# Attention pooling over 2,048 users: only the used mask rows travel, and in three late bursts ScalarE and GpSimd take the fourth bank of the pooling

## The edit

The mask tensor holds 48 rows (12 for each 32-row tile) in place of 128; each of its three pieces is loaded by four transfers of 12 rows, into a buffer that VectorE first sets to zero, and the pieces come behind chunks 6, 10 and 14 in place of 5, 10 and 16. In bursts 28, 29 and 30 VectorE leaves out the two users of the fourth bank. ScalarE copies that bank to SBUF, GpSimd multiplies the copy by the behaviours, and ScalarE sums each user's product by a copy with accumulation. TensorE then also waits for ScalarE's copy before it writes the banks again, and both stores of the output wait for the sums.

```diff
--- before.py
+++ after.py
@@ -28,11 +28,12 @@
 
 MASK_PIECES = ((0, 4), (4, 10), (10, GROUPS))
 MASK_AT_STEP = (5, 20, 44)
-MASK_AFTER = (5, 10, 16)
+MASK_AFTER = (6, 10, 14)
 
 
 PARTS = 3
 PART_ROWS = CHUNK
+USED_ROWS = PARTS * PART_ROWS
 
 
 
@@ -92,6 +93,15 @@
 
 LAST_COUPLE = CHUNKS // 2 - 1
 BURSTS = USERS // BURST
+
+
+HELPED = (28, 29, 30)
+HELPED_TILE = TILES - 1
+
+
+def pooled_by_vector(bursts):
+
+    return BURST * bursts - PAIR * sum(q < bursts for q in HELPED)
 
 
 def users_of(burst, tile):
@@ -172,6 +182,8 @@
         part2 = sb("part2", [128, L], bf16)
         parts = sb("parts", [128, PARTS_BUF, L], bf16)
         pooled_sb = sb("pooled_sb", [128, USERS])
+        copied = sb("copied", [128, 2, PAIR * L])
+        product = sb("product", [128, 2, PAIR, L])
 
         bank = [ctx.enter_context(nc.psum_tensor(f"bank{i}", [128, 512], fp32)) for i in range(8)]
         z1_ps, z2_ps, wide_ps, score_ps = bank[0:2], bank[2], bank[3:7], bank[7][:, 0:L]
@@ -189,6 +201,7 @@
         in_mask = [sem(f"in_mask{p}") for p in range(len(MASK_PIECES))]
         x_in = [sem(f"x_in{k}") for k in range(XBUF)]
         zeroed = sem("zeroed")
+        mask_zeroed = sem("mask_zeroed")
         idle_set = sem("idle_set")
         warmed = sem("warmed")
         w1_mixed = sem("w1_mixed")
@@ -221,6 +234,9 @@
         parts_done = sem("parts_done")
         wide_mm = sem("wide_mm")
         pooled = sem("pooled")
+        copy_done = sem("copy_done")
+        product_done = sem("product_done")
+        summed = sem("summed")
         stored = sem("stored")
 
         block = ctx.enter_context(nc.Block())
@@ -248,8 +264,10 @@
 
             def load_masks(p):
                 first, end = MASK_PIECES[p]
-                sp.dma_start(valid_i[:, first:end, :].rearrange("p g l -> p (g l)"),
-                             masks[:, first * L:end * L]).then_inc(in_mask[p], 16)
+                sp.wait_ge(mask_zeroed, p + 1)
+                for c in range(TILES):
+                    sp.dma_start(valid_i[TILE * c:TILE * c + USED_ROWS, first:end, :].rearrange("p g l -> p (g l)"),
+                                 masks[USED_ROWS * c:USED_ROWS * (c + 1), first * L:end * L]).then_inc(in_mask[p], 16)
 
             for i in range(CHUNKS):
                 load_x(i)
@@ -261,9 +279,11 @@
                     load_masks(MASK_AFTER.index(i))
 
             most = USERS - BLOCK
-            sp.wait_ge(pooled, most)
+            sp.wait_ge(pooled, pooled_by_vector(most // BURST))
+            sp.wait_ge(summed, PAIR * sum(q < most // BURST for q in HELPED))
             sp.dma_start(outT[:, 0:most], pooled_sb[:, 0:most]).then_inc(stored, 16)
-            sp.wait_ge(pooled, USERS)
+            sp.wait_ge(pooled, pooled_by_vector(BURSTS))
+            sp.wait_ge(summed, PAIR * len(HELPED))
             sp.dma_start(outT[:, most:USERS], pooled_sb[:, most:USERS]).then_inc(stored, 16)
             sp.wait_ge(stored, 32)
 
@@ -303,8 +323,23 @@
                 nc.gpsimd.tensor_tensor(wx[:, i % WBUF, :, :], wx_raw[:, i % 2, :, :],
                                         w_xbc[:, :].rearrange("p (a h) -> p a h", a=1).broadcast_to([128, CHUNK, H1]),
                                         ALU.add).then_inc(wx_ready, 1)
+            def multiply(n):
+
+                first = users_of(HELPED[n], HELPED_TILE)[0]
+                pool.wait_ge(copy_done, n + 1)
+                if n >= 2:
+
+                    pool.wait_ge(summed, PAIR * (n - 1))
+                nc.gpsimd.tensor_tensor(product[:, n % 2, :, :].rearrange("p m l -> p (m l)"),
+                                        xs[:, (first // CHUNK) % XBUF, first % CHUNK:first % CHUNK + PAIR, :].rearrange("p m l -> p (m l)"),
+                                        copied[:, n % 2, :], ALU.mult).then_inc(product_done, 1)
+
             for g in range((CHUNKS - 1 - SPLIT_LAG) // BATCH + 1, GROUPS):
                 split_weights(g)
+                if g == GROUPS - 2:
+                    multiply(0)
+            for n in range(1, len(HELPED)):
+                multiply(n)
 
         @block.scalar
         def _(act):
@@ -330,6 +365,14 @@
                     act.wait_ge(rest_done, g)
                 nc.scalar.activation(e[:, :], masked[:, :], ACT.Exp, bias=top[:, :], scale=-1.0,
                                      accum_out=e_sum[:, :]).then_inc(e_done, 1)
+
+            def sum_pair(n):
+
+                act.wait_ge(wide_mm, HELPED[n] + 1)
+                nc.scalar.activation(copied[:, n % 2, :], wide_of(HELPED[n])[HELPED_TILE][:, 0:PAIR * L], ACT.Copy).then_inc(copy_done, 1)
+                act.wait_ge(product_done, n + 1)
+                for m, u in enumerate(users_of(HELPED[n], HELPED_TILE)):
+                    nc.scalar.activation(product[:, n % 2, m, :], product[:, n % 2, m, :], ACT.Copy, accum_out=pooled_sb[:, u:u + 1]).then_inc(summed, 1)
 
             for i in range(STEPS):
                 if "X" in PLAN[i]:
@@ -351,6 +394,8 @@
                     second_tanh(couple, m)
                 if "x" in PLAN[i]:
                     exponentials(counted(i, "x"))
+            for n in range(len(HELPED)):
+                sum_pair(n)
 
         @block.vector
         def _(dve):
@@ -394,10 +439,13 @@
                     nc.vector.tensor_scalar(bias1[:, j, NEAR:CHUNKS], far_ps[:, j * (CHUNKS - NEAR):(j + 1) * (CHUNKS - NEAR)],
                                             b1_cols[j], 0.5, ALU.add, ALU.mult).then_inc(far_set, 1)
 
+            for first, end in MASK_PIECES:
+                nc.vector.memset(valid_i[:, first:end, :], 0).then_inc(mask_zeroed, 1)
+
             def set_penalty(p):
 
                 first, end = MASK_PIECES[p]
-                dve.wait_ge(in_mask[p], 16)
+                dve.wait_ge(in_mask[p], 16 * TILES)
                 nc.vector.tensor_scalar(penalty[:, first:end, :], valid_i[:, first:end, :], 0, PENALTY,
                                         ALU.is_equal, ALU.mult).then_inc(penalty_set, 1)
 
@@ -428,6 +476,8 @@
 
                 dve.wait_ge(wide_mm, q + 1)
                 for c in range(TILES):
+                    if q in HELPED and c == HELPED_TILE:
+                        continue
                     for m, u in enumerate(users_of(q, c)):
                         nc.vector.scalar_tensor_tensor(x_of(u), x_of(u), 1.0, wide_of(q)[c][:, m * L:(m + 1) * L],
                                                        ALU.mult, ALU.mult,
@@ -517,7 +567,9 @@
                     pe.wait_ge(far_set, CHUNK)
                 elif q < BURSTS - 1:
 
-                    pe.wait_ge(pooled, BURST * q)
+                    pe.wait_ge(pooled, pooled_by_vector(q))
+                    if q - 1 in HELPED:
+                        pe.wait_ge(copy_done, HELPED.index(q - 1) + 1)
                 for m in range(PAIR):
                     row = PAIR * pair + m
                     for c in range(TILES):
@@ -645,15 +697,15 @@
     later[H2, C_W3B3] = b3[0]
     per_core = []
     for c in range(CORES):
-        rows = np.zeros((128, GROUPS, L), np.int32)
+        rows = np.zeros((TILES * USED_ROWS, GROUPS, L), np.int32)
         for g in range(GROUPS):
             for k in range(BATCH):
                 for t in range(PARTS):
-                    at = TILE * k + PART_ROWS * t
+                    at = USED_ROWS * k + PART_ROWS * t
                     rows[at:at + CHUNK, g] = masks[c, g * BATCH + k]
         q = queries[c].T
         mine = dict(xT=behaviors[c].transpose(0, 2, 1), early=np.concatenate([q[:, 0:Q_NEAR], w1, b1_cols], axis=1), mid=mid,
-                    masks=rows.reshape(128, GROUPS * L), later=np.concatenate([q[:, Q_NEAR:], later[:, C_PICK:]], axis=1))
+                    masks=rows.reshape(TILES * USED_ROWS, GROUPS * L), later=np.concatenate([q[:, Q_NEAR:], later[:, C_PICK:]], axis=1))
         per_core.append({f"in_{name}": np.ascontiguousarray(mine[name]) for name in _ORDER})
 
     nc = bacc.Bacc("TRN2", target_bir_lowering=False, num_devices=1)
```

## The computation

```python
# per user: queries (128), user_behaviors (200, 128), masks (200) of 0 or 1
q = jnp.broadcast_to(queries[:, None, :], (B, L, twoD))
feats = jnp.concatenate([q, user_behaviors, q - user_behaviors, q * user_behaviors], axis=-1)
h = jax.nn.sigmoid(jnp.einsum('blf,fh->blh', feats, w1) + b1)      # 512 -> 80
h = jax.nn.sigmoid(jnp.einsum('blh,hk->blk', h, w2) + b2)          # 80 -> 40
scores = jnp.einsum('blk,ko->blo', h, w3) + b3                     # 40 -> 1
scores = jnp.where((masks != 0)[:, :, None], scores, NEG_LARGE)
attn = jax.nn.softmax(scores, axis=1)
return jnp.sum(attn * user_behaviors, axis=1)
```

## The kernel as it stood

| | before |
|---|---|
| time, median of 3 runs | 163.39 us (163.22 to 163.84) |
| the profiled execution's own time | 162.73 us |
| its span on the slowest core | 160.9 us (all cores 159.7 to 160.9) |
| PE (TensorE matmul) busy | 142.8 us, 89% |
| ACT (ScalarE) busy | 124.5 us, 77% |
| POOL (GpSimd) busy | 121.0 us, 75% |
| DVE (VectorE) busy | 107.0 us, 66% |
| chain that ended last | PE 83%, DVE 7%, DMA 5%, issue 2% |
| DMA | 28.90 MB, mean 180 GB/s |

### Profiler output for the unedited kernel

How to read it: one execution, slowest core, us unless ns; L and a number is a source line. 1 busy time by engine, 2 the same in 40 slices (tenths; PEclk the granted TensorE clock), 3 DMA queues, 4 the chain that set the end, 5 groups by cost and what they waited for, 6 DMA issues and landing times.

```text
span 160.9 us, 6940 instructions; the slowest of 8 cores (159.7 to 160.9 us)
## 1 busy us (share of the span) xinstructions
PE 142.8 (89%) x2664; PEld 82.8 (51%) x2664; DVE 107.0 (66%) x624; ACT 124.5 (77%) x354; POOL 121.0 (75%) x162
## 2 busy tenths in 40 slices
PE   7589969999999999999999999999999999996020
PEld 3267645656555556555555555565555565541010
DVE  6611530686867867676767676978677676767985
ACT  3179759898989888889889898989898888894000
POOL 1999739869797999898988989899989898502300
PEclk9999999999999999999999999999999999999955
DMA  5999998689876777787867767677667771000000
GB/s 126 216 295 317 319 319 240 192 258 294 222 205 196 196 168 208 183 204 198 205 200 191 192 185 198 177 204 208 200 193 193 198 199 39 4 8 0 0 31 2
DMA packets 10401, 28.90 MB, mean 180 GB/s; under 512 B 1280, under 2 KB 1792, under 8 KB 10368
## 3 DMA queue, kind: packets, MB, share of 16 engines
q1 hardware_dynamic: 10368, 28.46, 63.9%
HBM read 28.33 MB, written 0.13 MB: 177 GB/s over the span
## 4 chain that ended last, share of the span: by engine, by line
PE 83%; DVE 7%; DMA 5%; issue 2%; ACT 1%; SPq 1%; ACTq 0%; DVEq 0%
PE bank L474 42%; PE bank L492 29%; PE bank L507 7%; DVE xs L432 6%; PE bank L524 5%; DMA xs<-in_xT 5%; ACT t L347 1%; SPq L247 1%; PE bank L533 0%; ACT bank L331 0%; ACT t L322 0%; DVE part L419 0%; SPq L257 0%; DVE rest L424 0%; SPq L238 0%
## 5 line engine op out<-in xcount | busy, mean ns | idle before, releaser
L347 ACT ACTIVATE t<-bank,bias 128x200 f32<-128x200 f32 x256 | 88.6, 429 | 11.6 <-PE bank L474 7.7
L474 PE MATMUL bank<-xs,wx 128*32 128x200 f32 (+1 forms) x1536 | 83.1, 334 | 4.2 <-DMA xs<-in_xT 1.9
L432 DVE SCALAR_TENSOR_TENSOR xs<-xs,bank 128x200 f32<-128x200 f32 x256 | 74.8, 357 | 16.7 <-PE bank L524 16.7
L474 PEld LDWEIGHTS bank<-xs,wx 128*32 128x32 f32 (+1 forms) x1536 | 53.8, 105 | 41.4 <-issue 26.8
L303 POOL TENSOR_TENSOR wx<-wx_raw,w_xbc 128x320 f32<-128x320 f32 x63 | 56.0, 888 | 5.8 <-PE bank L474 0.9
L492 PE MATMUL bank<-t,w_all 128*9 128x400 f32 (+1 forms) x512 | 57.3, 501 | 0.2 <-ACT t L347 0.2
L322 ACT ACTIVATE t<-bank 128x400 f32<-128x400 f32 x64 | 32.9, 513 | 10.5 <-PE bank L492 10.5
L293 POOL TENSOR_TENSOR wx_raw<-early_sb,later_sb 128x320 f32<-128x320 f32 x48 | 34.6, 721 | 0.0
L275 POOL TENSOR_SCALAR part<-rest,later_sb 128x200 bf16<-128x200 f32 x16 | 12.5, 783 | 21.6 <-DVE rest L424 21.5
L432 DVE DVE_READ_ACCUMULATOR xs<-xs,bank 128x1 f32 x256 | 21.0, 82 | 0.0
L492 PEld LDWEIGHTS bank<-t,w_all 128*9 128x9 f32 (+1 forms) x512 | 14.5, 99 | 7.6 <-issue 5.0
(11 more groups left out here) (35 smaller groups left out, 26.0 us busy)
## 6 DMA issues: line engine op xcount, KB each, us to landing
xs<-in_xT SPq DMA_DIRECT2D x64, 400.0 KB, 4.1
valid_i<-in_masks SPq DMA_DIRECT2D x2, 600.0 KB, 8.7
valid_i<-in_masks SPq DMA_DIRECT2D x1, 400.0 KB, 11.2
early_sb<-in_early SPq DMA_DIRECT2D x1, 194.0 KB, 2.6
later_sb<-in_later SPq DMA_DIRECT2D x1, 148.5 KB, 8.4
mid_sb<-in_mid SPq DMA_DIRECT2D x1, 120.0 KB, 6.2
out<-pooled_sb SPq DMA_DIRECT2D x1, 120.0 KB, 1.7
out<-pooled_sb SPq DMA_DIRECT2D x1, 8.0 KB, 1.5
```

What stands on the lines that cost most here:

```text
L347: last = nc.scalar.activation(t1[:, i % T1BUF, j, :], z1_ps[n][:, m * L:(m + 1) * L], ACT.Tanh, bias=bias1[:, j, i:i + 1], scale=0.5)
L432: nc.vector.scalar_tensor_tensor(x_of(u), x_of(u), 1.0, wide_of(q)[c][:, m * L:(m + 1) * L], ALU.mult, ALU.mult, accum_out=pooled_sb[:, u: ...
L474: last = nc.tensor.matmul(z1_ps[n][at:at + units, m * L:(m + 1) * L], wx[:, i % WBUF, j, h:h + units], x_of(i * CHUNK + j), start=True, st ...
```

## Timing with the edit

Change in run time: -0.81%.

The changed kernel took 162.56 us in the median of 20 runs (161.43 to 181.1), the kernel before in the same comparison 163.63 us (162.39 to 183.37). The ratio is 0.9919, with a 95% interval of 0.9898 to 0.9940: 163.63 x 0.0081 = 1.3 us faster. The profiled execution took 162.28 us, its slowest core 160.5 us. (The medians are of all runs, while the ratios leave out disturbed ones such as those above 180 us, and the profile of the whole change's second comparison, which is of one, is not read.)

A forecast was written before the change was run, and what follows sets the result against it. TensorE was taken to set the pace up to about 146 us, then VectorE's pooling until 159.07 us. The sum was 163.39 - 1.5 - 0.1, about 161.8 us, with 160.9 to 162.6 us as range.

The forecast's parts named there:

- The tail: Bursts 28 to 30: VectorE drops six users, 6 x 0.284 = 1.70 us; both chains end about 1.5 us ahead of 159.07.
- The second chain: ScalarE and GpSimd, from 148.73 us: copy 0.51, product 1.1, pair of sums 1.15 us; third pair ends near 157.5 us.
- The start: First transfers: SyncE waits for zeroing about 0.8 us behind 10.85 us, issues four transfers for one; taken as slack.
- I take this as slack: SyncE's transfers at the start: eighth chunk leaves near 13.5 us rather than near 10, but is needed only near 21 us.
- The hold itself: SyncE before the mask transfers: waits until VectorE zeroes the first piece; eighth chunk leaves near 13.5, not near 10 us.
- The strongest rival in the prediction: Start: eighth chunk lands 11 us after issue, at 24.7 us; TensorE waits 3.8 us, total 165.7 us; slower overall given 0.07.
- The bytes saved: DMA at the start: 1 MB less, but TensorE hardly waits for data there; gain of nothing to 0.3 us.

## Review

### Why the prediction was right in its time and wrong in one step

The time was forecast as 161.8 us with a range of 160.9 to 162.6, and 162.56 us was measured, at the very end of the range, with a gain of 1.3 us where about 1.6 were forecast. The main cause of the gain is the one that was forecast: VectorE pools six users fewer behind the last score matmuls, and the kernel ends 1.75 us sooner behind them. One step, on the start of the kernel, is wrong, and that the time still fell inside the range is partly luck: the tail gave 1.75 us where 1.5 were put down, and the start, put down as costing nothing, took about 0.5 us back here. In a second comparison the same change gained only 163.10 x 0.0045 = 0.7 us (ratio 0.9955, 0.9922 to 0.9988).

**The tail: right.** The forecast was that the end moves forward by the six users that VectorE no longer pools, 6 x 0.284 = 1.70 us, and that the other two engines keep up, for about 1.5 us in all. From the start of the last score matmuls to the last store it was 12.27 to 12.29 us on every core before and 10.53 or 10.54 us after: 1.75 us. VectorE's chain sets the end as before, with bursts of 1.70 us in place of 2.27 us. With this part of the change alone, and the masks as before, the kernel took 160.95 us against 163.16 us, ratio 0.9899 (0.9844 to 0.9954).

**The second chain: right, and shorter than priced.** This is the work of ScalarE and GpSimd for the three pairs of users. I put a copy at 0.51 us, a product at 1.1 and a pair of sums at 1.15 us (twice the 0.55 us given for one is 1.10). The copy took 0.48 us and the product 1.03 us; the pair of sums took 0.81 us, from 151.55 to 152.36 us. The exponential was the wrong likeness: at 0.43 us it is slower than the plain copy with accumulation, 0.37 and 0.35 us, and the next instruction starts before the accumulator's read of 0.19 us has ended. So ScalarE was done 0.72 us ahead of VectorE, not level with it.

**The start: wrong, and this is where the rest of the gain went.** The step that failed is "I take this as slack", said of SyncE, which issues the transfers in order and stands before the first mask transfer until VectorE has zeroed the buffer. The measured outcome is thus a difference: 1.75 us gained at the tail, and some 0.5 to 1.4 us given back by that wait. With the mask part alone the kernel was slower, 163.87 us against 163.16 us, ratio 1.0062 (1.0022 to 1.0102). With the whole change, and only the first piece's memset moved to about 2.9 us, into idle time of VectorE, it took 160.92 and 160.86 us in two comparisons, ratios 0.9879 (0.9842 to 0.9915) and 0.9869 (0.9840 to 0.9897); the whole change beside the second of these took 162.79 us, ratio 0.9955 (0.9922 to 0.9988), and 163.10 x (0.9955 - 0.9869) = 1.4 us is what the moved memset gave back there. The twelve small transfers are not to blame: with the wait kept and each piece one transfer of 128 rows, it was 162.32 us, ratio 0.9947 (0.9919 to 0.9974), as with the whole change within the intervals.

The hold itself was foreseen: I had the eighth chunk of behaviours leave near 13.5 us, and on the eight cores it left between 13.02 and 15.67 us, on the slowest core last, with VectorE's first memset at 12.37 us and the four issues taking 2.50 us. The strongest rival in the prediction was that TensorE would then wait for this chunk for 3.8 us (its own 13.5 + 11 = 24.5 us, less 21 us, gives 3.5). It doesn't: behind 16 us no core of the changed kernel waits for data. What it waits for has no releaser in the profile: gaps of up to 2.9 us, behind 433, 683, 933 or 1182 matmuls and weight loads. Of the 24 cores of three profiled executions in which SyncE waits for the zeroing (the whole change, the mask part alone, the wait with single transfers), 9 lost 1.5 us or more in such gaps between 16 and 60 us; of the 32 cores of four in which it doesn't stand there (before, the tail part alone, the earlier zeroing twice), 2 did.

The slowest of the eight cores sets the time, so such a stall on one of them shows in it. The last score matmuls start on the last core at 148.10 us with the whole change and at 149.40 us with the wait and single transfers, and at 146.63 and 146.44 us in the two profiles with the memset moved. About half of the loss is on the average core: over all runs, the median of the mean span of a core was 159.3 and 159.0 us with the whole change in its two comparisons and 158.3 and 158.2 us with the memset moved, and that of the slowest core 160.8 and 161.0 against 159.1 us. The gaps are not shown to be all of it: in the one profile of the whole change, two cores (6 and 7) are late with gaps of 0.2 us and none, behind a stretch in which the granted clock was 0.72 and 0.60 (12 to 16 us). Such stretches stand in the profile of the kernel before too, on three cores, and whether the wait makes them more frequent is open.

What the gaps are is argued, and no run shows it by itself. Equal numbers of instructions between them point to the supply of instructions. The profile lists 21 packets, 0.34 MB, on a queue named "instruction" (and 12 packets, 0.10 MB, on a second one), beside the data on the same 16 DMA engines: 0.34 MB / 21 = 16 KB each. The Trainium skill, "Runtime: NRT & Kernel Launch", section "Instruction fetch mechanics", says that an engine's instructions come in 16 KiB blocks of 256, fetched over a DMA queue of the sequencer's own, and that the cost of crossing into a new block is mostly hidden. The load of the DMA engines alone doesn't tell it: in the six microseconds from 18 us core 0 moved 322 GB/s before and 308 GB/s with the wait and single transfers, and lost 1.3 and 2.1 us. The order differs: with the whole change, four chunks are issued one after the other behind the wait, in 1.81 us on the slowest core, where before they followed the first layer; but with single transfers those four took 3.7 to 4.3 us, and the loss is there as well.

**The bytes saved: right that they bring little at most.** Of the 28.90 MB, 1.0 MB went. I counted nothing to 0.3 us for it. With the whole change and the first memset moved, so with those bytes saved, the ratio was 0.9879, with the shared bank alone and all the bytes 0.9899, with intervals that overlap, and the mean span of a core was 158.3 against 158.5 us (medians of six runs each): a gain of 0.2 us is possible and not shown.

### What to carry to other kernels

A queue that issues in order passes every wait on to all that stands behind it: before a transfer is given a new condition, see when the condition is met and what is issued next, and put the producer (here a memset of 0.72 us) into idle time ahead of it. In work that all cores do alike, look at the latest core as well as at the median: a stall that hits one core in three, as here 9 of 24, will in most runs hit at least one of eight. A tail in which one engine works and others are idle is a good place to share work: here the gain was within 0.1 us of the instructions taken away, on every core.

### What the runs showed of the hardware that was not expected

- TensorE can stop for 0.2 to 2.9 us while the profile names no data, weights or bank that it waits for, in these kernels always behind the same numbers of instructions (683 on one core, 933 on another). Such a gap stands in the waits as "issue".
- A long gap can cost more than itself. With the mask part alone, core 5 stood for 2.92 us, and the granted clock between 24 and 32 us was 0.79, a mean of its two levels of 2.4 and 1.2 GHz; a 128x200 matmul took up to 0.54 us there in place of 0.33. The kernel before has a gap of 1.55 us at the same place on its core 5, a granted clock of 1.00 behind it, and its last score matmuls 2.63 us earlier (146.81 against 149.44 us), for a gap that is 1.37 us shorter. It isn't always so: gaps of 2.37, 2.10 and 2.52 us on cores 0, 3 and 6, with the mask part alone, left the granted clock at 1.00. The Trainium skill, "TensorE: Matmul & The Clock Gate", section "What's actually happening", gives these two levels, the lower for an idle engine and the higher for a busy one; the trace of core 5 agrees, and on cores 0, 3 and 6 a gap of that length didn't bring the lower one.
- A plain copy with accumulation on ScalarE took 0.35 to 0.37 us for 200 columns, where the exponential took 0.43 us.
